# Second phase of an f32 linear + LoRA + routed-memory kernel: splits of h two steps ahead, aux at the end of a step, router stages spread out, x + h of the last two batches made early

## The diff under test

- The low and high parts of h have four buffers instead of two (`h_sp`), are made two steps ahead of their use, and the loads are four steps ahead; the first are made within the last tiles of the first phase.
- `aux_pass` goes to the end of a step, and its `add_out` to VectorE's next step. Aux of batch b runs in row b + 2, so it starts in row 2.
- The router's stages lie on separate steps (score, mask, normalise, transpose, z), with buffers of their own for each token group; the query of step 0 of a row is put off to step 1.
- In rows 0 and 1, which have no aux, r = x + h of batches 6 and 7 is made by GpSimd and stored in a DRAM tensor (`r_dram`). It is loaded in row 7 over the parts of `Wu1` that are no longer needed.
- Behind row 7 stands a written-out sequence: the router of batch 7 with a bank per token group, the 16 aux tiles of batch 6 (copied out by ScalarE, added by GpSimd) among its stages, and then the 16 of batch 7 (added by VectorE).

```diff
+        h_sp = [at(where, f"h_sp{i}", [P, 2, S], f32r)
+                for i, where in enumerate((at_v + 8 * K, at_v + 12 * K, at_lora, at_lora + 4 * K))]
+        r67 = [at(where, f"r67_{k}", [P, 2, S]) for k, where in enumerate(wu_at)]
...
+        rep = at(at_xop + 28 * K, "rep", [P, 2, S])
+        att = at(at_wraw, "att", [P, TT, S])
+        q_top = at(at_wraw + 8 * K, "q_top", [BOT, S])
...
+        SCORE_AT = {2: 0, 5: 1, 8: 2, 11: 3}
+        MASK_AT = {3: 0, 6: 1, 9: 2, 12: 3}
+        NORM_AT = {4: 0, 7: 1, 10: 2, 13: 3}
+        TURN_AT = {5: 0, 8: 1, 11: 2, 14: 3}
+        Z_AT = {9: 0, 15: 1}
+
+
+        NPRE = 2 * KT
+        NAUX = STEPS - NPRE
 
         def aux_of(step):
-            a = step - AUX_LAG
-            return a if 0 <= a < NAUX else None
+            return step - NPRE if step >= NPRE else None
+
+
+        def score_bank(i):
+            return s_ps if i < (NB - 1) * TT else u_ps[i % TT]
+
+        def turn_bank(i):
+            return wz_ps if i < (NB - 1) * TT else (wz_ps, s_ps, u_ps[0], u_ps[1])[i % TT]
+
+        def z_bank(b, half):
+            return wz_ps if b < NB - 1 or half == 0 else s_ps
+
+        def aux_place(a):
+            b, o = a // KT, a % KT
+            if b < NB - 2:
+                return aux_bank
+            if b == NB - 2:
+                return (aux_bank, q_ps)[o % 2]
+            return (u_ps[2], u_ps[3], u_ps[0], u_ps[1])[o % 4]
...
+            def load_r(n):
+                if n < NPRE:
+                    b, o = NB - 2 + n // KT, n % KT
+                else:
+                    b, o = (n - NPRE) // KT, n % KT
+                if n == 0:
+                    sp.wait_ge(main_done, TILES)
+                    sp.wait_ge(wl_ready, TILES)
+                    stored(NPAIR - 1)
+                wait(sp, r_ready, n - 3)
+                sp.dma_start(r_x[:, n % 4, :], x[b, o]).then_inc(rxh_in[n % 4], 16)
+                if 4 <= n < NPRE + 4:
+                    sp.wait_ge(step_out[n % 4], 16 * (n // 4))
+                elif n >= NPRE + 4:
+                    sp.wait_ge(out_ready, n - 4 - NPRE + 1)
+                sp.dma_start(r_h[:, n % 4, :], h_dram[b, o]).then_inc(rxh_in[n % 4], 16)
+
+            def load_last(k):
+                sp.wait_ge(h_used, (NB - 1) * KT + k + 1)
+                if k == 0:
+                    for i in range(4):
+                        sp.wait_ge(step_out[i], 16 * NPRE // 4)
+                sp.dma_start(r67[k][:], r_dram[k]).then_inc(r67_in[k], 16)
...
+                if q == M3 and o == 2 and p == NPAIR - 1:
+                    for m in range(4):
+                        load_h(m)
...
+            load_r(0)
+            load_r(1)
+            for step in range(STEPS):
+                if step + 4 < STEPS:
+                    load_h(step + 4)
+                if step + 2 < STEPS:
+                    load_r(step + 2)
+                if step >= (NB - 1) * KT + 3:
+                    load_last(step - (NB - 1) * KT - 3)
+            for k in range(KT - 3, KT):
+                load_last(k)
+            for o in range(KT):
+                sp.wait_ge(last6_ready, o + 1)
+                sp.dma_start(out[NB - 2, o], r67[o][:, 0, :]).then_inc(last_out, 16)
+            for o in range(KT):
+                sp.wait_ge(last7_ready, o + 1)
+                sp.dma_start(out[NB - 1, o], r67[o][:, 1, :]).then_inc(last_out, 16)
...
+            for n in range(STEPS):
+                pool.wait_ge(rxh_in[n % 4], 32 * (n // 4 + 1))
+                pool.tensor_tensor(r_h[:, n % 4, :], r_h[:, n % 4, :], r_x[:, n % 4, :], ADD).then_inc(r_ready, 1)
+            pool.wait_ge(r_ready, STEPS)
+            for o in range(KT):
+                pool.wait_ge(r67_in[o], 16)
+                pool.wait_ge(ev_ready, o + 1)
+                pool.tensor_tensor(r67[o][:, 0, :], o_st[:, o % 4, :], r67[o][:, 0, :], ADD).then_inc(last6_ready, 1)
...
+            def store_pre(n):
+                act.wait_ge(r_ready, n + 1)
+                act.dma_start(r_dram[n % KT, :, n // KT, :], r_h[:, n % 4, :]).then_inc(step_out[n % 4], 16)
 
             def store_out(a):
                 act.wait_ge(out_ready, a + 1)
-                act.dma_start(out[a // KT, a % KT], o_st[:, a % 4, :]).then_inc(out_in[a % 4], 16)
-
-            for step in range(ROWS * KT):
+                act.dma_start(out[a // KT, a % KT], o_st[:, a % 4, :]).then_inc(step_out[a % 4], 16)
+
+            def store_step(step):
+                if step < NPRE:
+                    store_pre(step)
+                else:
+                    store_out(step - NPRE)
...
+            def evacuate(o):
+                a = NAUX + o
+                act.wait_ge(aux_done, a + 1)
+                if o < 4:
+                    act.wait_ge(step_out[o], 16 * STEPS // 4)
+                else:
+                    act.wait_ge(last6_ready, o - 3)
+                act.activation(o_st[:, o % 4, :], aux_place(a)[:], ACT.Copy).then_inc(ev_ready, 1)
...
+                if step + 2 < STEPS:
+                    h_hi(step + 2)
...
+                if step > 0:
+                    store_step(step - 1)
+
+            b, i = NB - 1, (NB - 1) * TT
+            query_copy(b)
+            gelu(b, 0)
+            gelu(b, 1)
...
+            add_sums(TILES - 1)
...
+            def add_last(o):
+                a = NAUX + KT + o
+                dve.wait_ge(aux_done, a + 1)
+                dve.wait_ge(r67_in[o], 16)
+                dve.tensor_tensor(r67[o][:, 1, :], aux_place(a)[:], r67[o][:, 1, :], ADD).then_inc(last7_ready, 1)
...
+                if step + 2 < STEPS:
+                    h_lo(step + 2)
+                a = aux_of(step - 1)
+                if a is not None:
+                    add_out(a)
...
+            b, i = NB - 1, (NB - 1) * TT
+            add_out(NAUX - 1)
+            query_sum(b)
+            gelu_sum(b, 0)
+            gelu_sum(b, 1)
+            query_lo(b)
+            gelu_sum(b, 2)
+            gelu_sum(b, 3)
+            selected(i)
+            selected(i + 1)
+            masked(i)
+            selected(i + 2)
+            masked(i + 1)
...
+            for o in range(KT):
+                add_last(o)
...
+                if a <= NAUX:
+                    wait(pe, out_ready, a)
+                elif a == NAUX + 1:
+                    pe.wait_ge(qf_ready, NB)
+                elif a < NAUX + KT:
+                    pe.wait_ge(ev_ready, o - 1)
+                elif o >= 4:
+                    pe.wait_ge(last7_ready, o - 3)
+                ps = aux_place(a)[:]
...
+                if c >= 1:
                     if k in TURN_AT:
                         turn_pass(b * TT + TURN_AT[k])
                     if k in Z_AT:
                         z_pass(b, Z_AT[k])
+                    if k == 2:
+                        learned_pass(b)
...
+                u_pass(step)
+                if k == 1:
+                    query_pass(step - 1)
+                if k > 0:
                     query_pass(step)
-                if 1 <= c <= NB and k in SCORE_AT:
+                if c >= 1 and k in SCORE_AT:
                     attention_pass(b * TT + SCORE_AT[k])
+                a = aux_of(step)
+                if a is not None:
+                    aux_pass(a)
...
+            b, i, a = NB - 1, (NB - 1) * TT, NAUX
+            aux_pass(a)
+            aux_pass(a + 1)
+            for t in range(TT):
+                score_pass(i + t)
+            learned_pass(b)
+            for t in range(TT):
+                attention_pass(i + t)
+                if t > 0:
+                    aux_pass(a + 1 + t)
+            aux_pass(a + 5)
+            turn_pass(i)
+            aux_pass(a + 6)
+            turn_pass(i + 1)
+            aux_pass(a + 7)
+            turn_pass(i + 2)
+            z_pass(b, 0)
+            aux_pass(a + 8)
+            turn_pass(i + 3)
+            aux_pass(a + 9)
+            z_pass(b, 1)
+            for o in range(10, 2 * KT):
+                aux_pass(a + o)
```

More of the change, by code:

```diff
@@ L270, in bass_adaln_ffn @@
         hr_in = [sem(f"hr_in{i}") for i in range(4)]
-        rx_in = [sem(f"rx_in{i}") for i in range(4)]
-        rh_in = [sem(f"rh_in{i}") for i in range(4)]
+        rxh_in = [sem(f"rxh_in{i}") for i in range(4)]
         hh_ready = sem("hh_ready")
@@ L304, in bass_adaln_ffn @@
         out_ready = sem("out_ready")
-        out_in = [sem(f"out_in{i}") for i in range(4)]
-        TOPK_STEPS = 5
+        step_out = [sem(f"step_out{i}") for i in range(4)]
+        r67_in = [sem(f"r67_in{i}") for i in range(KT)]
+        ev_ready = sem("ev_ready")
+        last6_ready = sem("last6_ready")
+        last7_ready = sem("last7_ready")
+        last_out = sem("last_out")
+        SEL_STEPS = 3
+        MSK_STEPS = 2
         GATE_STEPS = 8
@@ L545, in load_t, with load_h, stored @@
                 sp.dma_start(t_res[:, o, :], w[HT + o, :, 0:WT]).then_inc(tb_in[o], 16)
+            def load_h(m):
+                c, k = m // KT, m % KT
+                if m == 0:
```

(156 more changed lines are left out.)

187 lines of the change are left out of this document (107 added, 80 removed).

## The computation

```python
h = einsum('bsd,od->bso', x, W) + bias + lora(x)             # first phase
# second phase, all from h
query  = h @ Wq.T                                            # 64 wide
scores = (query @ Wr.T) @ (aux_keys @ Wr.T).T / sqrt(48) + log_rel
top8   = top_k(scores, 8)
attn   = query . aux_keys[top8] / 8 + log_rel[top8]
w      = softmax(attn)
aux    = (w @ aux_values[top8]) @ Wvd.T @ Wvu.T              # z (128 wide), then 2048
learned = gelu(h @ Wu1.T + bu1) @ Wu2.T + bu2
u      = clip(0.5 * log1p(var(h)) / mean(log1p(var(h))) + 2.5 * sigmoid(learned), 0, 5)
gate   = sigmoid(gate_w1 * clip((u - 0.5) / 1.5, 0, 1) + gate_bias), 0 where < 0.05
out    = x + h + gate * aux
```

## Baseline

| | |
|---|---|
| time before, median of 3 (lowest to highest) | 2245.46 us (2236.41 to 2247.35) |
| the profiled execution, own time / span | 2234.41 / 2232.6 us |
| TensorE matmul busy | 2027.0 us, 91% |
| VectorE, ScalarE, GpSimd busy | 1247.6, 686.6, 478.1 us |
| HBM read, written | 322.61 MB, 92.27 MB |
| mean granted TensorE clock | 0.947 |

### One profiled run, no edit

How to read it: one execution, slowest core, us unless ns; L and a number is a source line. 1 busy time by engine, 2 the same in 40 slices (tenths; PEclk the granted TensorE clock), 3 DMA queues, 4 the chain that set the end, 5 groups by cost and what they waited for, 6 DMA issues and landing times. The chain is left out here.

```text
span 2232.6 us, 24897 instructions
## 1 busy us (share of the span) xinstructions
PE 2027.0 (91%) x8682; PEld 1623.7 (73%) x8682; DVE 1247.6 (56%) x1632; ACT 686.6 (31%) x1035; POOL 478.1 (21%) x307
## 2 busy tenths in 40 slices
PE   7788979999999999999999999998888888888945
PEld 6566857887777888888888888786776776777733
DVE  3484558644368736458736458634555545555443
ACT  3322323332235333234333234432222213212210
POOL 4564234110021211012201012000222222222224
PEclk9889989999999999999999999999999999998956
DMA  6676558555466745356745356622555554555547
GB/s 219 232 254 234 197 182 264 179 184 171 159 202 200 235 130 189 124 197 219 236 129 185 131 196 219 211 71 76 174 190 183 188 190 168 188 191 171 194 132 268
DMA packets 194050, 416.57 MB, mean 187 GB/s; under 512 B 26564, under 2 KB 27588, under 8 KB 193798
## 3 DMA queue, kind: packets, MB, share of 16 engines
q1 hardware_dynamic: 147846, 322.68, 44.9%
q10 hardware_dynamic: 46080, 92.30, 10.9%
HBM read 322.61 MB, written 92.27 MB: 186 GB/s over the span
## 5 line engine op out<-in xcount | busy, mean ns | idle before, releaser
L1481 PE MATMUL bank<-xop,wsp 128*128 128x512 f32 x1792 | 716.6, 400 | 52.8 <-DVE xop L1063 38.5
L1482 PE MATMUL bank<-xop,wsp 128*128 128x512 f32 x1792 | 706.8, 394 | 0.0
L1483 PE MATMUL bank<-xop,wsp 128*128 128x512 f32 x1792 | 705.2, 394 | 0.0
L1481 PEld LDWEIGHTS bank<-xop,wsp 128*128 128x128 f32 x1792 | 341.3, 190 | 142.0 <-DVE xop L1063 43.6
L1482 PEld LDWEIGHTS bank<-xop,wsp 128*128 128x128 f32 x1792 | 341.5, 191 | 75.0 <-issue 3.8
L1483 PEld LDWEIGHTS bank<-xop,wsp 128*128 128x128 f32 x1792 | 341.1, 190 | 73.7
L1063 DVE TENSOR_TENSOR wsp<-wraw,wsp 128x1024 fp32r<-128x1024 f32 x216 | 288.1, 1334 | 166.0 <-ACT wsp L771 165.7
L771 ACT ACTIVATE wsp<-wraw 128x1024 fp32r<-128x1024 f32 x216 | 227.9, 1055 | 304.8 <-PE bank L1483 266.4
L765 POOL TENSOR_TENSOR r_h<-r_h,r_x 128x512 f32<-128x512 f32 x128 | 167.0, 1305 | 620.5 <-DMA r_h<-h_dram 620.5
L1519 PE MATMUL bank<-h_sp,wu 128*128 128x512 f32 x512 | 215.6, 421 | 13.6 <-DVE h_sp L1063 13.6
L1145 DVE TENSOR_TENSOR sums<-sums,stage 128x1024 f32<-128x1024 f32 x116 | 164.0, 1414 | 93.5 <-ACT stage L857 93.5
(11 more groups left out here) (154 smaller groups left out, 2073.5 us busy)
## 6 DMA issues: line engine op xcount, KB each, us to landing
xraw<-in_x SPq DMA_DIRECT2D x264, 256.0 KB, 4.2
wraw<-in_w SPq DMA_DIRECT2D x131, 512.0 KB, 3.8
wraw<-t_dram SPq DMA_DIRECT2D x104, 512.0 KB, 3.5
h_dram<-stage ACTq DMA_DIRECT2D x128, 256.0 KB, 4.0
hraw<-h_dram SPq DMA_DIRECT2D x128, 256.0 KB, 3.7
r_x<-in_x SPq DMA_DIRECT2D x128, 256.0 KB, 4.1
r_h<-h_dram SPq DMA_DIRECT2D x128, 256.0 KB, 3.4
out<-o_st ACTq DMA_DIRECT2D x128, 256.0 KB, 3.5
```

The lines of the kernel that those rows point to most:

```text
L1481: pe.matmul(ps, wsp[:, slot, 0, f], x_hi(i), start=(k == 0), stop=False)
L1482: pe.matmul(ps, wsp[:, slot, 0, f], x_lo(i), start=False, stop=False)
L1483: last = pe.matmul(ps, wsp[:, slot, 1, f], x_hi(i), start=False, stop=(k == HT - 1))
```

## On the chip

The edit saved 8.7% of the run time.

| | before | after |
|---|---|---|
| median (lowest to highest) | 2241.77 us (2236.41 to 2247.35) | 2047.72 us (2044.16 to 2047.95) |
| ratio, with 95% interval | | 0.913 (0.9102 to 0.9159) |
| span of the profiled execution | 2232.6 us | 2046.2 us |
| mean granted clock | 0.947 | 0.979 |

The kernel became 194 us faster; the forecast was 2130 us, that is 115 us off, with 2090 us as its low end.

What follows compares the result with a forecast made beforehand. The prediction took the second phase to be paced by TensorE's waits between short pieces, not by matmuls alone. Its terms, 70 + 15 + 45 - 15 = 115 us off 2245, gave 2130 us, range 2090 to 2185.

Steps and rivals of the forecast that it cites:

- The waits: From 1560 to 2120 us: TensorE's waits, 65.1 us on the aux bank and 9.3 us on h, lose some 70 us.
- The clock: From 1560 to 2120 us, at clock 0.93: half of the 7% on some 490 busy us returns, 15 us off.
- The added DMA: Rows 0 and 1 get four tiles per step, near 300 GB/s, and row 7 six: 15 us charged.
- The rival of the forecast: Rows 0 and 1: load plus addition serialise to 7.5 us for each of 32 steps, giving 2335 us; chance of slower 0.04.
- The tail: Behind the last h step, 112 us: loads of r taken out, router overlapped with batch 6's tiles, 45 us off.
- h two steps ahead: Second phase: h's parts made two steps early remove 9.3 us of waits, counted within the 70 us taken off.

## Afterwards

### Why the forecast had the direction right and fell short by 80 us

**The main cause.** In the kernel before, VectorE masked a token group's scores in front of the addition that frees the single aux bank. The masking waits for the attention matmuls at the end of TensorE's step, and TensorE's next instruction waits for the addition: 65 us of waits, of which some 56 us stand at 24 scores, 2.25 to 2.93 us each. With only the addition put ahead and the masking one step later, in VectorE's program and nowhere else, the kernel before went from 2235.2 to 2120.4 us, 115 of the 194 us. With the old order put back into the kernel after (aux at the start of TensorE's step, the addition behind the masking), everything else of the change kept, it went from 2047.7 to 2181.0 us. The steps with aux then took 5.80 us each instead of 4.45, 129 us in all, 76 of them waits.

**The waits: near in size, wrong in reason and in part misplaced.** The forecast took 70 us off for 65.1 us of waits on the aux bank and 9.3 us of waits on h, and they were gone; with 7 us of waits on the query's bank, 82 us went. It put both kinds into the stretch from 1560 to 2120 us, but all waits on h lay before it. It explained the gain on aux by 14 matmuls that would now lie between two aux passes. That was so before, too, with one aux pass in each step. What had to change was what stands ahead of the addition in VectorE's program: with the addition moved alone, the wait turned into one on the low part of h (38 us in 24 waits), and the kernel took 2170.0 us. Only with the masking moved as well did it take 2120.4 us.

**The clock: the term that failed most.** The forecast took half of the 7% by which the clock was short, on 490 us: 15 us. In the kernel after the clock is 1.00 over 423 us of those steps, so all of it came back. The steps with aux gained 117 us, of which 72 us were TensorE's waits before. The other 45 us are mostly the clock: 7% of the 549.5 us that they took is 38 us. With the old order put back into the kernel after, 129 us were lost there, 76 us of them waits, and the clock was 0.91, which is 50 us. In the mean these waits thus cost some 1.7 times themselves. Behind one of 2.85 us the matmuls ran 0.42 us apart for some 6 us, instead of 0.23. Not every wait did this: in the kernel before the clock fell behind some 20 of the 30 waits on the addition, the six of 1.46 us among them, and stayed at 1.00 behind others, such as one of 2.58 us that ended at 1989.47 us (the clock was 1.00 up to 2001 us). The Trainium skill, "TensorE: Matmul & The Clock Gate", section "Wait — 56ns, not 53.3ns?", gives 426.7 ns between matmuls of 512 columns at 1.2 GHz and 215.7 ns at 2.4. The slow pace agrees with this trace (0.43 us); at full clock these f32 matmuls start 0.228 us apart, a little slower than that figure, and the measurement decides.

**The added DMA: a charge for nothing.** The forecast charged 15 us for the tiles of r in the first two rows and the double loads in the last. In the kernel after, the steps up to the first aux pass moved 298 GB/s at a DMA share of 0.86, and TensorE was busy 117.8 of 120 us: the added transfers cost nothing that can be seen there, nor in the last row, where TensorE was busy throughout, so this term missed by 15 us. The 12 us that this stretch gained (3.64 us a step against 4.02) are not the DMA's doing. Some 10 us are the waits on h and on the query's bank that went; with the two moves in VectorE's program alone, and no added DMA, the stretch was down to 3.75 us a step already. Transfers there took 4.1 to 4.7 us in the median from issue to landing, with loads issued two to four steps ahead. The rival of the forecast, load and addition in series at 7.5 us a step in those rows, did not come.

**The tail: near.** The forecast took 45 us off 112 by taking the loads of r out and by overlapping the router with batch 6's tiles; it was 51. The shares were not what it had in mind. The moves in VectorE's program alone brought 21 us there (25 us with the addition moved and the masking left). The overlap of the four token groups is worth 12 to 15 us: without it the tail took 73 instead of 61 us, and the kernel 2063.0 us. What is left, some 19 us (91.5 against 73), belongs to the rest together: the early r, the added banks, and the additions that GpSimd took over. These were not run apart. The clock in the tail, which the forecast had noted at 0.61 without a term for it, was 0.84.

**h two steps ahead: undersized.** The forecast gave it the 9 us of waits that stood in the trace. With the parts of h made in their own step the kernel after took 2099.5 us, 52 more. In the steps with aux the kernel before had no wait on h, because TensorE came late anyway: with the addition alone moved ahead, 38 us of waits on h appeared there. But with both moves only 5.8 us of them were left, without an early h. So the 52 us hold for the kernel after, where aux stands at the end of TensorE's step; what it would have been worth with aux at the start stays open. For the same reason the shares measured do not add up: 133 us (the old order put back), 52 us (h's parts made in their own step) and 15 us (the last router one token group after the other) are each what one part is worth with all the others in place.

Together, by the spans of the two traces: the waits 82 us against 70, the clock and what else lies beside the waits 47 against 15, the DMA 0 against a charge of 15, the tail 51 against 45, and 4 us ahead of the first u matmul that had no term. These misses of 12, 32, 15, 6 and 4 us turn the forecast's 115 us into 184 of the 186 between the spans. The rest of the 194 us is the spread between executions: the profiled one of the kernel before was 7 us below its median.

### What to carry to other kernels

Read a wait of the bottleneck engine through to what its releaser was doing: here the releaser had its data, but an operation that waited for the bottleneck engine itself stood in front of it in program order. Put what frees the bottleneck first in a step, and what waits for the end of the bottleneck's step one step later, before buying buffers or lookahead; that was 115 of 194 us. Where such waits of TensorE come with a granted clock below 1.00 in their stretch, count the clock's shortfall in full beside them (here waits of 76 us cost 129), and treat a small wait on a producer as a lower bound of what it may cost when the larger waits are gone: moving the addition alone turned none in the steps with aux into 38 us.

### What the runs showed of the hardware that was not expected

With the old order put back into the kernel after, 30 waits of 1.85 to 2.85 us brought the mean clock of the stretch to 0.91, although TensorE was busy in 481 of its 557 us. With the parts of h made in their own step, 24 waits of 1.4 us in the mean left it at 0.99 over 467 us. With the addition alone moved ahead, 24 waits of 1.6 us on h beside 13 us of others gave 0.97 over 507 us. The length of a wait alone does not tell: in the kernel before four waits on h of 2.16 to 2.49 us, between 1510 and 1560 us, left the clock at 1.00. And DMA at 298 GB/s, beside GpSimd's additions of 1.3 us for each tile, did not slow TensorE visibly: 117.8 of 120 us busy.
